# Sums of the FFN weights on ScalarE, their ternary form ahead of batch 0's attention, and the FFN loads on another queue

**Profile.** The page is one execution under the profiler, slowest core; times in us unless marked ns, Lnnn a source line. Parts: engine busy times, 40 slices in busy tenths (PEclk is TensorE's granted clock), DMA queues, the critical chain, the costliest instruction groups (busy, mean ns, idle before and its releaser), DMA issues.

```text
span 107.7 us, 1702 instructions
## 1 busy us (share of the span) xinstructions
PE 91.8 (85%) x639; PEld 66.9 (62%) x640; DVE 80.4 (75%) x172; ACT 40.9 (38%) x80; POOL 29.1 (27%) x50
## 2 busy tenths in 40 slices
PE   1979899999978999999799689796978986857990
PEld 1964688887745888755477466593855622334980
DVE  0076959604999767928994779999969789999981
ACT  3202633000021025588677542207124955554440
POOL 7953060610000004338385320001020030044400
PEclk9999999999999999999999999999999999999999
DMA  1999999999960399910000000000000000000023
GB/s 11 340 420 417 384 259 243 234 255 287 408 253 3 87 389 414 357 47 0 0 6 3 0 0 0 6 0 0 0 0 0 0 0 0 0 0 0 6 73 121
DMA packets 6877, 13.52 MB, mean 126 GB/s; under 512 B 726, under 2 KB 4534, under 8 KB 6358
## 3 DMA queue, kind: packets, MB, share of 16 engines
q1 hardware_dynamic: 5798, 11.46, 31.8%
q10 hardware_dynamic: 864, 1.31, 4.0%
q0 software_dynamic: 208, 0.66, 2.7%
HBM read 9.70 MB, written 0.52 MB: 95 GB/s over the span
## 4 chain that ended last, share of the span: by engine, by line
PE 49%; DVE 23%; ACT 9%; DMA 6%; issue 6%; POOL 4%; ACTq 0%
PE ps L612 12%; DMA in_region<-ctx_t 6%; PE ps L562 5%; DVE tern L1251 5%; DVE negmax L1034 4%; PE ps L699 4%; PE ps L680 3%; PE ps L570 3%; PE ps L586 3%; PE ps L640 3%; PE ps L840 3%; PE ps L603 3%; PE ps L803 3%; PE ps L636 3%; ACT probs_region L503 2%
## 5 line engine op out<-in xcount | busy, mean ns | idle before, releaser
L1034 DVE TENSOR_REDUCE negmax<-ps 128x4 f32<-128x1024 f32 (+1 forms) x12 | 14.3, 1221 | 7.6 <-PE ps L640 7.4
L403 POOL TENSOR_SCALAR_AFFINE_SELECT probs_region<-probs_region 128x256 f32<-128x256 f32 x16 | 6.5, 407 | 25.5 <-ACT probs_region L462 25.3
L462 ACT ACTIVATE probs_region<-ps 128x512 f32<-128x512 f32 x16 | 9.3, 599 | 8.9 <-PE ps L680 8.9
L388 POOL TENSOR_TENSOR rstd<-vareps,minus_half 128x2 f32<-128x2 f32 (+2 forms) x6 | 4.2, 709 | 24.2 <-DVE vareps L979 24.1
L803 PE MATMUL ps<-tern,xq_t 128*128 128x512 bf16 x31 | 7.9, 380 | 1.8 <-ACT probs_region L503 1.3
L612 PE MATMUL ps<-wvo_region 128*128 128x256 f32 x32 | 9.0, 388 | 0.4 <-issue 0.4
L640 PE MATMUL ps<-k_region,q_region 96*128 96x128 bf16 (+1 forms) x64 | 8.8, 245 | 0.0
L680 PE MATMUL ps<-q_region,k_region 99*128 99x256 bf16 (+1 forms) x64 | 8.0, 246 | 0.2 <-ACT probs_region L462 0.2
L636 PE MATMUL ps<-mask,ident 128*128 128x256 bf16 (+1 forms) x24 | 7.4, 309 | 0.6 <-DVE negmax L1034 0.6
L612 PE MATMUL ps<-wqk_region 128*128 128x256 f32 x32 | 7.8, 382 | 0.0
L640 PEld LDWEIGHTS ps<-k_region,q_region 96*128 96x128 bf16 x64 | 5.6, 98 | 1.9
(11 more groups left out here) (138 smaller groups left out, 200.0 us busy)
## 6 DMA issues: line engine op xcount, KB each, us to landing
wqk_region<-w_q SPq DMA_DIRECT2D x1, 1024.0 KB, 8.0
wqk_region<-w_k SPq DMA_DIRECT2D x1, 1024.0 KB, 9.7
k_region<-probs_region SPq DMA_DIRECT2D x4, 256.0 KB, 4.1
wvo_region<-w_v SPq DMA_DIRECT2D x1, 1024.0 KB, 8.8
wvo_region<-wo_t SPq DMA_DIRECT2D x1, 1024.0 KB, 10.6
wg_sb<-wg_t SPq DMA_DIRECT2D x1, 1024.0 KB, 5.1
wu_sb<-wu_t SPq DMA_DIRECT2D x1, 1024.0 KB, 7.1
wd_sb<-wd_t SPq DMA_DIRECT2D x1, 1024.0 KB, 11.1
```

Source lines behind the costliest of these rows:

```text
L403: pool.affine_select(out=diag, in_=diag, compare_op=ALU.is_ge, fill=0.0, base=0, pattern=[[0, unit[2]], [1, P]], channel_multiplier=-1).th ...
L462: act.activation(l2_probs(b, L2_UNITS[n]), l2_bank(b, n, L2_UNITS[n]), ACT.Exp, scale=X_SCALE)\
L1034: dve.tensor_reduce(negmax[:, b, qt, h0:h0 + nh], banks(l1_slot(n), 2).rearrange("p (h k) -> p h k", h=nh), AX, ALU.max, negate=True).then ...
```

**Timings so far.**

| what | value |
|---|---|
| median time | 109.87 us |
| profiled execution, its own time | 109.78 us |
| its span in the trace | 107.7 us |
| TensorE busy | 91.8 us (85%) |
| VectorE busy | 80.4 us (75%) |
| ScalarE busy | 40.9 us (38%) |
| GpSimd busy | 29.1 us (27%) |
| granted TensorE clock | full speed in all 40 slices |
| chain that ended last, by engine | PE 49%, DVE 23%, ACT 9%, DMA 6%, issue 6%, POOL 4% |
| chain: batch 1's row maxima of the second attention (line 1071) begin | 81.35 us |

**Reference program.**

```python
x = x + cross_attention(layernorm(x), ctx, ctx)     # 16 heads of 16, causal, softmax
x = x + attention(layernorm(x))                     # one head, w_q w_k w_v w_o of 1024 x 256, causal
x = x + ffn(layernorm(x))                           # bitlinear, 256 -> 1024 -> 256

def _weight_quant(w):
    scale = 1.0 / jnp.clip(jnp.mean(jnp.abs(w)), 1e-05)
    return jnp.clip(jnp.round(w * scale), -1.0, 1.0) / scale
def _bitlinear(x, w):
    return jnp.einsum('bsi,oi->bso', _act_quant(x), _weight_quant(w))
def _L0_ffn_ref(x, w_gate, w_up, w_down):
    gate = jax.nn.silu(_bitlinear(x, w_gate))
    up = _bitlinear(x, w_up)
    return _bitlinear(gate * up, w_down)
```

**Modification.** SyncE's queue no longer carries w_o and the three FFN matrices; ScalarE issues them once w_v of the second attention has landed. ScalarE sums the absolute values in an activation with an accumulator, and writes the discarded elementwise result into the buffers of the ternary weights. The matmul of the sums, the thresholds and the ternary passes stand earlier in their engines' programs, the pieces of `wvo` later.

```diff
@@ -352,10 +352,6 @@
                 sp.dma_start(q_stack[SLOT_ROWS:STACK, b], shift_t[:, b, :]).then_inc(shift_dma[b], 16)
 
             stack_shift(0)
-            load("wo", wo_sb[:], wo_t.rearrange("(k p) n -> p k n", p=P))
-            load("wg", wg_sb[:], wg_t.rearrange("(k p) n -> p k n", p=P))
-            load("wu", wu_sb[:], wu_t.rearrange("(k p) n -> p k n", p=P))
-            load("wd", wd_sb[:], wd_t.rearrange("(k p) n -> p k n", p=P))
             stack_shift(1)
             for r in range(NT):
                 sp.wait_ge(o_done, r + 1)
@@ -448,6 +444,11 @@
             q_copy(1)
             for b in range(NB):
                 stack_q(act, "act", b)
+            act.wait_ge(ld["wsv"], 16)
+            load("wo", wo_sb[:], wo_t.rearrange("(k p) n -> p k n", p=P))
+            load("wg", wg_sb[:], wg_t.rearrange("(k p) n -> p k n", p=P))
+            load("wu", wu_sb[:], wu_t.rearrange("(k p) n -> p k n", p=P))
+            load("wd", wd_sb[:], wd_t.rearrange("(k p) n -> p k n", p=P))
 
             def copy(wait_for, count, dst, src, done):
                 act.wait_ge(wait_for, count)
@@ -461,6 +462,12 @@
                     act.wait_ge(l2_done, NL2 * b + n + 1)
                     act.activation(l2_probs(b, L2_UNITS[n]), l2_bank(b, n, L2_UNITS[n]), ACT.Exp, scale=X_SCALE)\
                         .then_inc(exp_done, 1)
+
+            def weight_sum(i):
+
+                act.wait_ge(ld[("wg", "wu", "wd")[i]], 16)
+                act.activation(tern[i][:], ffn_w[i][:].rearrange("p a n -> p (a n)"), ACT.Abs, accum_out=wabs[:, i:i + 1])\
+                    .then_inc(wabs_done, 1)
 
             def pv_copy(b, half, done):
                 copy(pv_done, 2 * b + half + 1, pv_sb[:, b, 2 * half:2 * half + 2, :].rearrange("p g t -> p (g t)"),
@@ -512,15 +519,20 @@
 
             copy(a_done, 1, a_sb[:].rearrange("p k n -> p (k n)"), bank(AB_BANK), a_evac)
             shift_copy(0)
-            exps(0, range(0, 6))
+            weight_sum(0)
+            weight_sum(1)
+            exps(0, range(0, 3))
+            weight_sum(2)
+            exps(0, range(3, 5))
             shift_copy(1)
+            exps(0, range(5, 9))
             copy(b_done, 1, b_sb[:].rearrange("p k n -> p (k n)"), bank(AB_BANK), b_evac)
-            exps(0, range(6, NL2))
+            exps(0, range(9, NL2))
             exps(1, [0, 1])
             pv_copy(0, 1, pv_hi)
-            exps(1, range(2, 7))
+            exps(1, range(2, 6))
             attn_copy(0)
-            exps(1, range(7, NL2))
+            exps(1, range(6, NL2))
             pv_copy(1, 0, pv_lo)
             pv_copy(1, 1, pv_hi)
             xn2_copy(0)
@@ -663,6 +675,11 @@
                                 shift[:, b, qt].rearrange("p s h -> p (s h)"), ident16[:])
                 last.then_inc(sht_done, 1)
 
+            def weight_sums():
+
+                pe.wait_ge(wabs_done, 3)
+                mm(bank(3, 3), ones32[:], wabs[:], start=True, stop=True).then_inc(wsum_done, 1)
+
             def l2(b, units):
                 if 0 in units:
                     pe.wait_ge(shift_dma[b], 16)
@@ -846,10 +863,11 @@
             wqk(range(0, PRE))
             pe.wait_ge(xt_evac, NB)
             stacked(0)
-            for u in range(4):
+            l1(0, [0])
+            for u in range(1, 5):
                 l1(0, [u])
-                wqk([12 + u])
-            l1(0, [4, 5])
+                wqk([11 + u])
+            l1(0, [5])
             stacked(1)
             l1(1, [0])
             pe.wait_ge(ld["wsv"], 16)
@@ -860,47 +878,45 @@
             l1(1, [1])
             wvo([1, 2])
             l1(1, [2])
-            wvo([3, 4])
+            wvo([3])
             l1(1, [3])
-            wvo([5, 6])
+            wvo([4, 5])
             l2(0, [0])
             l1(1, [4])
-            wvo([7])
-            l2(0, [1])
-            wvo([8])
-            l2(0, [2])
+            wvo([6])
+            l2(0, [1, 2])
             l1(1, [5])
+            l2(0, [3])
+            wvo([7, 8])
+            l2(0, [4])
             wvo([9])
-            l2(0, [3])
+            shift_turn(1)
+            weight_sums()
             wvo([10, 11])
-            l2(0, [4])
-            wvo([12, 13])
             l2(0, [5])
-            wvo([14])
-            shift_turn(1)
-            wvo([15])
+            wvo([12])
             l2(0, [6])
             pv(0, 0)
-            l2(0, [7, 8, 9])
+            wvo([13])
+            l2(0, [7, 8])
+            wvo([14, 15])
+            l2(0, [9])
             pv(0, 1)
             l2(0, [10, 11])
+            l2(1, [0])
             pv(0, 2)
-            l2(1, [0, 1, 2, 3])
+            l2(1, [1, 2, 3])
             pv(0, 3)
-            l2(1, [4])
+            l2(1, [4, 5])
             pe.wait_ge(sht_evac, 2)
             pv_turn(0)
-            l2(1, [5])
-
-            pe.wait_ge(wabs_done, 3)
-            mm(bank(3, 3), ones32[:], wabs[:], start=True, stop=True).then_inc(wsum_done, 1)
-            l2(1, [6])
             pv(1, 0)
+            l2(1, [6, 7])
             attn_turn(0)
-            l2(1, [7, 8, 9])
+            l2(1, [8])
             pv(1, 1)
             oproj(0)
-            l2(1, [10, 11])
+            l2(1, [9, 10, 11])
             pv(1, 2)
             pv(1, 3)
             xn2_turn(0)
@@ -1236,13 +1252,6 @@
                 dve.wait_ge(wthr_done, 1)
                 settle()
 
-            def weight_sum(i):
-
-                dve.wait_ge(ld[("wg", "wu", "wd")[i]], 16)
-                dve.tensor_reduce(wabs[:, i:i + 1], ffn_w[i][:].rearrange("p a n -> p (a n)"), AX, ALU.add,
-                                  apply_absolute_value=True).then_inc(wabs_done, 1)
-
-
             def ternary_low(i):
                 mark(dve.tensor_scalar(tern[i][:], ffn_w[i][:].rearrange("p a n -> p (a n)"), wthr[:, i:i + 1], None, ALU.is_le))
 
@@ -1254,23 +1263,20 @@
 
             maxima(0)
             maxima(1)
-            weight_sum(0)
-            pv_copy()
-            weight_sum(1)
-            weight_sum(2)
-            normalise(0)
             thresholds()
             ternary_low(0)
+            pv_copy()
+            ternary(0, tern_gu)
+            ternary_low(1)
+            ternary(1, tern_gu)
+            normalise(0)
+            ternary_low(2)
             residual2(0)
             layer_norm(1, x2, xn2, xn2_done)
-            ternary(0, tern_gu)
+            ternary(2, tern_d)
             normalise(1)
-            ternary_low(1)
-            ternary(1, tern_gu)
             residual2(1)
             layer_norm2_and_maxima()
-            ternary_low(2)
-            ternary(2, tern_d)
             residual3(0)
             residual3(1)
             dve.wait_ge(x3_done, QT)
```

**Forecast.** TensorE was taken to work almost without a gap from 33 to about 60 us, with VectorE's order setting the end later. The terms +1.0 - 0.8 = +0.2 us gave 110.1 us, range 108.0 to 112.1 us.

**Outcome.** New time over old: 1.092, so slower.

The changed kernel takes 119.9 us (median of four executions, 119.77 to 120.31 us), the kernel before 109.76 us beside it. The ratio is 1.092, with a 95% interval of 1.088 to 1.097: 10 us slower. The profiled span grew from 107.7 to 118.0 us. In the experiments executions of one and the same kernel differ with the TensorE clock that they were granted, so their single times are given with that clock where it matters.

The account below looks back on a forecast made before the run.

Parts of the forecast that it names:

- The output projection and the residual after it come 1.0 us later.: Batch 0's output projection and the residual behind it, at 59.85 us before, were estimated to come 1.0 us later.
- The way to a clearly slower kernel: Loads start late or share DMA engines with the shift transfer; late sums, scores wait for ScalarE, TensorE stands 2 us: 112.0 us.
- TensorE waits 0.5 us for the third sum.: At the third sum of absolute values, moved off VectorE, TensorE was estimated to wait 0.5 us.
- The normalisation begins late by the passes ahead of it, at 55.6 us.: Two full ternary pairs and a low pass put batch 0's normalisation at about 55.6 us instead of 54.03 us.
- 0.8 us come back later.: Ternary work leaving later stretches returns 0.3 us at batch 1's residual, 0.7 us at the third; scores limit this to 0.8 us.

**Why the prediction was wrong.**

The prediction was 110.1 us (108.0 to 112.1), the measured time 119.9 us. The main cause is two waits of TensorE that the change makes, each followed by a stretch at half its clock: 3.0 us for a 24 KB transfer that now shares the DMA engines with the FFN loads, and 2.5 us for GpSimd's masking, which stands still beside VectorE's ternary passes.

The runs lead from the old kernel to the new one in three steps, each time set beside the old kernel on the same chip. With the loads moved alone the kernel was 4.4 us slower (114.4 against 110.0 us). With the sums on ScalarE and TensorE's new order as well, it was 5.1 us slower (115.1 us). With the ternary passes early too, which is the whole change, it was 10.1 us slower. So the loads cost 4.4 us, the early passes 5.0 us, and the sums with TensorE's order 0.7 us, which isn't split further.

Two reservations. Three of four executions with the loads moved alone lost clock behind the wait; the fourth kept it and was only 2.35 us slower. And with the passes put back and two of the four loads issued later, but the sums on ScalarE at other places, the kernel still took 113.9 us: TensorE's wait for the transfer was gone, and a new one of 1.6 us stood behind ScalarE's third sum.

- **"The output projection and the residual after it come 1.0 us later."** This is the step that failed. The residual came 10.65 us later (59.85 to 70.50 us). The 1.0 us was worked out as if a ternary pass cost only VectorE's own time, and the sum had no term at all for the loads moved to another queue, nor for the clock. The trace shows a select of 128x256 on GpSimd at 2.26 us beside a pass of 2.34 us, against 0.41 us elsewhere; with the passes cut into eight pieces the same select took 0.41 us again. The Trainium skill, "SBUF — State Buffer", section "Who interferes with whom", says that VectorE and GpSimd share a pair of ports to SBUF, and that the one that comes first holds it for its whole instruction, where VectorE's has two inputs in SBUF and GpSimd's reads there, or where VectorE's is in a two-port mode. This trace agrees, in that each select that met a pass which had already begun ended 0.3 to 0.6 us after that pass. The idle time of VectorE was a free place for the passes only as long as GpSimd had nothing to do in it, and it had just the masking that TensorE waits for.

- **The way to a clearly slower kernel: the loads share the DMA engines with the shift transfer, TensorE stands still 2 us more, 112.0 us.** The sharing was named and the wait was sized fairly, 2.2 to 3.2 us in the traces; but it stood outside the sum, with 0.30 for any time slower by over 1%, and its path was another. It was to run over late sums and scores that wait for ScalarE. In the changed kernel the loads were done earlier than before (the last landed at 42.8 us against 48.2 us), and TensorE waited for the transfer itself. The price also left out the clock. The granted clock was 1.00 in every window of the kernel before; behind the wait of 3.0 us it was 0.50 from 44 to 47 us, which is the lower of TensorE's two levels, 1.2 of 2.4 GHz. One execution of the kernel with the loads moved alone kept its clock and took 112.4 us, the others 114.4 to 114.7 us: by this the wait of about 2 us costs as much again behind it. That 112.4 us lies near the 112.0 us is no support for the path described.

- **What the loads needed was looked at, not whom they meet.** Moved off SyncE's queue they no longer stood behind the transfer. Issued from ScalarE's queue only 0.4 us ahead of the transfer, in the old kernel otherwise unchanged, they still held it up, and the kernel took 116.3 us. The Trainium skill, "DMA: Bandwidth & Descriptors", section "Issuing engines are not separate DMA queues", says that transfers of all issuing engines run on the same 16 DMA engines and interleave. That run agrees with it: another queue separated nothing. Whether what was lost is the order in one queue or the 1.3 us by which the loads began earlier than before isn't shown.

- **TensorE waits 0.5 us for the third sum.** It didn't; the matmul of the sums ran at 48.70 us behind the transposition of batch 1's shift, without a wait of its own. But TensorE came to that place 3.1 us later than before (48.48 against 45.38 us), and the sum had ended at 47.4 us. Whether TensorE would have waited if it had not been late itself isn't shown.

- **The normalisation begins late by the passes ahead of it, at 55.6 us.** It began at 63.25 us, and the trace puts 1.48 us of idle time in front of it, for TensorE: the passes had ended by 61.8 us. The step describes a real limit all the same. When the passes were cut into pieces and took 4.2 us longer, the normalisation was the next thing that TensorE waited for, 4.9 us.

- **0.8 us come back later.** 0.35 us came back: from the first residual to the end it was 47.85 us (107.7 - 59.85) and is 47.5 us (118.0 - 70.50). The reason given, that batch 1's maxima also need the scores, was right. The third residual moved up against the second one by 1.55 us (70.47 to 77.65 us before, 81.18 to 86.80 us after), and of this all but 0.4 us was lost again: VectorE now waits 0.71 us for the scores ahead of the maxima at 91.61 us. Three sums less on VectorE, 6.5 us of its busy time, were worth that little, because TensorE set the pace there.

**What to carry to other kernels.**

Before work is put into an engine's idle time, look at what the other engines do in that stretch: a long VectorE instruction over SBUF beside GpSimd's, or a large load beside a small transfer that somebody waits for, is paid by the engine that waits for the small one. A small urgent transfer was in time here when it stood ahead of the loads in one queue, or had 1.25 MB instead of 3.25 MB ahead of it; another queue by itself didn't protect it. And count a new hole of 2 to 3 us in a busy TensorE about twice, since its clock may halve behind it: the loads moved alone gave 2.35 us at full clock and 4.4 us otherwise.

**What the runs showed that I had not expected.**

- A GpSimd select that takes 0.41 us alone took 2.26 us beside one VectorE pass of 2.34 us, and 0.41 us beside the same pass in pieces of 256 columns. VectorE paid as well: the second full pass took 2.60 us instead of 2.35 us, and the eight pieces of one full pass 4.08 us beside GpSimd's selects, 3.25 us with less beside them.
- A 24 KB transfer took 7.0 us from issue to landing beside loads on the other queue, and 7.65 us when it was issued 0.4 us behind the first of them.
- The fall of TensorE's clock behind a hole isn't certain. With the loads moved alone the same program kept 1.0 in one of four executions (112.38 us) and had 0.983 to 0.985 in three (114.4 to 114.7 us). With the passes put back and two of the loads later, where a hole of 1.6 us stood in the trace, it was again one of four (112.43 us against 113.5 to 114.6 us). The traces kept are of executions in which the clock fell; that the others had the same holes is assumed.
- A DMA that ScalarE issues is not held back by the activation before it in its program: the first load was issued at 34.34 us, in the same moment in which the copy ahead of it began, so "issued behind the copy" put it 0.4 us ahead of the transfer that waits for that copy. In the kernel that issues w_up behind the first sum, the issue stands at 38.51 us and the sum began at 38.50 us.
